# Attention heads in two halves of the array: 48 contraction rows per head, alternating score matmuls, rows stored in six slots

### What is the reference?

```python
# layer 0
xn = _layernorm(x)
x = x + _L0_attn_ref(xn, w_qkv, w_out) + _L0_ffn_ref(xn, ...)   # causal attention; 8 experts, the best 2 gated
# layer 1
xn = _layernorm(x)
x = x + _L1_attn_ref(xn, ...) + _L1_ffn_ref(xn, ...)            # window of 32 keys; FP4-quantised feed-forward
# attention of either layer, per batch and head
scores = jnp.einsum('bhqd,bhkd->bhqk', q, k) * scale            # d = 8
weights = softmax(scores + mask)
out = jnp.einsum('bhqk,bhkd->bhqd', weights, v)
```

### What does the change do?

A head's score contracts over 6 products of parts (6 slots of 8 rows, 48 rows; 51 with the maximum) where 9 stood before; the products mid*lo, lo*mid and lo*lo are no longer computed. Two of a step's four heads lie at partitions 0 to 50 of the ring, two at 64 to 114. By-query and by-key matmuls of one fill are issued alternately, from different halves. The DRAM copy holds all six slots of q and of k (q and k once each per part before), in the order in which the ring reads them; a load is 4 transfers of 48 rows of 2 KB (2 transfers of 72 rows of 4 KB before), and the maxima go in 2 transfers instead of 1. The wait for the maxima stands ahead of the by-query matmuls of the first fill. The last fill(s) of a step and the hidden and probability buffers are laid out accordingly.

```diff
-KR = KP * KP * C
+NS = 6
+KR = NS * C
 KM = KR + KP
+JH = P // 2
+PAIR = HG // 2
+SLOTS = {"q": (slice(0, 3), slice(3, 6, 2), slice(4, 5)), "k": (slice(2, 5), slice(1, 6, 4), slice(0, 1))}
...
-    for h in range(0, HG, 2):
-        for g in (h, h + 1):
-            fills.append(Fill([(g, tile(3), 0, wide[3])], (P, 3 if by_query else 0, 1, 1),
-                              [(0, 1, wide[3], 3, g)]))
...
+    sides = (0, 1) if by_query else (1, 0)
+    for r in range(PAIR):
+        for h in (PAIR * j + r for j in sides):
+            fills.append(Fill([(h, tile(3), 0, wide[3])], (P, 3 if by_query else 0, 1, 1),
+                              [(0, 1, wide[3], 3, h)]))
...
-                    if sm == "q":
-                        for p in range(KP):
-                            sp.dma_start(qb[:, p], parts_of(n, b)[:, 0, p]).then_inc(s("q_stored" + ab, n), 16)
-                    else:
-                        sp.dma_start(kb.rearrange("p c h t -> (c h) p t"),
-                                     parts_of(n, b)[:, 1]).then_inc(s("k_stored" + ab, n), 16)
+                    for p, at in enumerate(SLOTS[sm]):
+                        slots = len(range(NS)[at])
+                        sp.dma_start(to[:, at], parts_of(n, b)[:, i, p].unsqueeze(1).to_broadcast([P, slots, T])
+                                     ).then_inc(s(sm + "_stored" + ab, n), 16)
...
-                stored(n, it, k, "q")
-                sp.dma_start(q_ring[0:KR, r], qb.unsqueeze(0).to_broadcast([KP, KP * C, HG, T])
-                             ).then_inc(s(f"qk_loaded{r}", n), 16)
-                stored(n, it, k, "k")
-                sp.dma_start(k_ring[0:KR, r], kb.unsqueeze(1).to_broadcast([KP * C, KP, HG, T])
-                             ).then_inc(s(f"qk_loaded{r}", n), 16)
+                for m, ring, rows in (("q", q_ring, q_rows), ("k", k_ring, k_rows)):
+                    stored(n, it, k, m)
+                    for j in range(2):
+                        g = 2 * (k % CH) + j
+                        sp.dma_start(ring[JH * j:JH * j + KR, r],
+                                     rows[n][bass.ds(batch, 1), :, :, g].rearrange("b s c r t -> (b s c) r t")
+                                     ).then_inc(s(f"qk_loaded{r}", n), 16)
...
-                        sp.dma_start(q_ring[KR:KM, r], m_rows[:, (k + 1) % 2, :]).then_inc(s(f"m_loaded{r}", n), 16)
+                        for j in range(2):
+                            sp.dma_start(q_ring[JH * j + KR:JH * j + KM, r],
+                                         m_rows[KP * PAIR * j:KP * PAIR * (j + 1), (k + 1) % 2, :]
+                                         ).then_inc(s(f"m_loaded{r}", n), 16)
...
+                    for i in range(max(len(fill1.blocks), len(fill2.blocks))):
+                        if ahead and i < len(fill1.blocks):
+                            h, t, at, w = fill1.blocks[i]
+                            lo, hi = JH * (h // PAIR), P * (t + 1)
+                            pe.matmul(bank1[:, at:at + w], q_ring[lo:lo + KR, r1, h % PAIR, P * t:P * (t + 1)],
+                                      k_ring[lo:lo + KR, r1, h % PAIR, hi - w:hi], start=(i == 0), stop=False,
+                                      skip_group_check=True)
+                        if now and i < len(fill2.blocks):
+                            h, t, at, w = fill2.blocks[i]
+                            lo = JH * (h // PAIR)
+                            pe.matmul(bank2[:, at:at + w], k_ring[lo:lo + KM, r2, h % PAIR, P * t:P * (t + 1)],
+                                      q_ring[lo:lo + KM, r2, h % PAIR, P * t:P * t + w], start=(i == 0), stop=False,
+                                      skip_group_check=True)
...
                     for f in range(nf):
-                        if alive(it, k, 2):
-                            by_query(it, k + 2, f)
-                        if alive(it, k, 0):
-                            if f == 0:
-                                pe.wait_ge(s(f"m_loaded{k % RING}", n), 16 * (it + k // RING + 1))
-                            by_key(it, k, f)
+                        if f == 0 and alive(it, k, 0):
+                            pe.wait_ge(s(f"m_loaded{k % RING}", n), 32 * (it + k // RING + 1))
+                        scores(it, k, f)
```

More of the change, by code:

```diff
@@ L40 @@
 UP_FREE, ROWS_FREE, DOWN_FREE = UPB, 2, TB + 1
-STORED = {"q": 16 * KP, "k": 16}
+STORED = {"q": 16 * KP, "k": 16 * KP}
 LN_STEPS = TB + 18
 GUESS = 0x5F3759DF
-PBANKS, PB1 = 10, 5
+PBANKS = 10
 class Fill:
@@ L61, in causal_fills, with window_fills @@
     tile = (lambda t: t) if by_query else (lambda t: TB - 1 - t)
-    for h in range(0, HG, 2):
-        for g in (h, h + 1):
-            fills.append(Fill([(g, tile(3), 0, wide[3])], (P, 3 if by_query else 0, 1, 1),
-                              [(0, 1, wide[3], 3, g)]))
-            fills.append(Fill([(g, tile(2), 0, wide[2]), (g, tile(0), wide[2], wide[0])],
-                              (P, 2, 2, 1) if by_query else (P, 0, 2, 3),
-                              [(0, 1, wide[2], 2, g), (wide[2], 1, wide[0], 0, g)]))
-        fills.append(Fill([(h, tile(1), 0, wide[1]), (h + 1, tile(1), wide[1], wide[1])],
-                          (P, 1 if by_query else 0, 2, 2), [(0, 2, wide[1], 1, h)]))
+    sides = (0, 1) if by_query else (1, 0)
[3 more added lines that the diff above has]
+                              [(0, 1, wide[3], 3, h)]))
+        for h in (PAIR * j + r for j in sides):
+            fills.append(Fill([(h, tile(2), 0, wide[2]), (h, tile(0), wide[2], wide[0])],
+                              (P, 2, 2, 1) if by_query else (P, 0, 2, 3),
+                              [(0, 1, wide[2], 2, h), (wide[2], 1, wide[0], 0, h)]))
+        if r == 0:
+            for h in (PAIR * j for j in sides):
+                fills.append(Fill([(h, tile(1), 0, wide[1]), (h + 1, tile(1), wide[1], wide[1])],
+                                  (P, 1 if by_query else 0, 2, 2), [(0, 2, wide[1], 1, h)]))
+    return fills
+def window_fills(by_query):
+    fills = []
+    sides = (0, 1) if by_query else (1, 0)
+    wide = P + WIN
+    for r in range(PAIR):
+        for h in (PAIR * j + r for j in sides):
+            tiles = range(1, TB) if by_query else range(TB - 1)
+            fills.append(Fill([(h, t, wide * i, wide) for i, t in enumerate(tiles)], (wide, 0, TB - 1, 1),
+                              [(0, TB - 1, wide, 1, h)]))
+    for h in (PAIR * j for j in sides):
+        last = 0 if by_query else TB - 1
+        fills.append(Fill([(h + r, last, P * r, P) for r in range(PAIR)], (P, 0, PAIR, 1), [(0, PAIR, P, 0, h)]))
     return fills
@@ L84, in kernel_body @@
         NQ = TB * I
-        q_rows = [nc.dram_tensor(f"q_rows{n}", [B, C, KP, H, T], BF16).ap() for n in range(2)]
-        k_rows = [nc.dram_tensor(f"k_rows{n}", [B, KP, C, H, T], BF16).ap() for n in range(2)]
+        q_rows, k_rows = ([nc.dram_tensor(f"{m}_rows{n}", [B, NS, C, 2 * CH, PAIR, T], BF16).ap() for n in range(2)]
+                          for m in "qk")
         x = sb("x", [P, NT, D])
@@ L125, in kernel_body @@
         gates_t = [xt[0:E], xn[0:E].rearrange("p t d -> p (t d)")]
-        q_ring = sb("q_ring", [P, RING, HG, T], BF16)
-        k_ring = sb("k_ring", [P, RING, HG, T], BF16)
+        q_ring = sb("q_ring", [P, RING, PAIR, T], BF16)
+        k_ring = sb("k_ring", [P, RING, PAIR, T], BF16)
+        hidden = sb("hidden", [P, NQ])
         v_aug = sb("v_aug", [P, 2, TB, HG, 32])
@@ L130, in kernel_body @@
         mxf = sb("mxf", [P, 3, TB, HG])
-        mxp = sb("mxp", [P, 2, TB, KP, HG], BF16)
+        mxp = sb("mxp", [P, 2, TB, 2, KP, PAIR], BF16)
         m_rows = sb("m_rows", [KP * HG, 2, T], BF16)
@@ L137, in kernel_body @@
         wd_t = sb("wd_t", [P, 3, D])
-        arena_own = 2 * PB1 * 512
-        probs = [[arena[:, w * i:w * (i + 1)] for i in range(2)] for w in (PBANKS, PB1)]
         flat = arena[:, :, :].rearrange("p a b -> p (a b)")
@@ L144, in cut, with prob @@
             return flat[:, at:at + n]
+        p1 = [causal_fills(True), window_fills(True)]
+        p2 = [causal_fills(False), window_fills(False)]
+        W1 = P + WIN
+        prob_at = [[sum(x.width for x in fills[:f]) for f in range(len(fills) + 1)] for fills in p2]
+        arena_own = 2 * prob_at[1][-1]
+        def prob(n, k, f, at, w):
+            return cut(k % 2 * prob_at[n][-1] + prob_at[n][f] + at, w)
         own = cut(arena_own, 2 * PBANKS * 512 - arena_own)
@@ L162, in hidden_of @@
                 return wdn[:].rearrange("p u d -> p (u d)")[:, 0:NQ]
-            return q_ring[:, 2:4].rearrange("p r h t -> p (r h t)").bitcast(F32)[:, 0:NQ]
+            return hidden[:]
         xns = [xn[:]] + [cut(i * T, T).rearrange("p (t d) -> p t d", d=D) for i in range(B - 1)]
@@ L227, in kernel_body @@
             s(name)
[L229 to L236, removed]
         S1 = ps[0:2]
@@ L357, in store_rows @@
             def store_rows(n, b):
```

(64 more changed lines are left out.)

4 lines of the change are left out of this document (2 added, 2 removed).

### Where does the old version spend its time?

The page is one execution under the profiler, slowest core; times in us unless marked ns, Lnnn a source line. Parts: engine busy times, 40 slices in busy tenths (PEclk is TensorE's granted clock), DMA queues, the critical chain, the costliest instruction groups (busy, mean ns, idle before and its releaser), DMA issues.

```text
span 683.0 us, 13951 instructions
## 1 busy us (share of the span) xinstructions
PE 611.9 (90%) x4745; PEld 435.5 (64%) x4745; DVE 404.5 (59%) x922; ACT 317.2 (46%) x546; POOL 97.5 (14%) x325
## 2 busy tenths in 40 slices
PE   2284899999999989999999999999995886998996
PEld 2271345555555456899988998998894553655554
DVE  7946678777777312511838564854667669455542
ACT  1051245656666731453556456344731363444453
POOL 8600112112112100000000000000001212223220
PEclk9985579999999995999999999999997996999999
DMA  6025412122121010000001000000021112222202
GB/s 224 0 76 187 169 53 61 49 69 63 46 68 36 3 33 1 1 1 0 1 1 48 1 0 23 23 0 0 23 92 35 50 59 81 74 72 80 87 13 62
DMA packets 18662, 33.58 MB, mean 49 GB/s; under 512 B 1656, under 2 KB 13760, under 8 KB 18368
## 3 DMA queue, kind: packets, MB, share of 16 engines
q1 hardware_dynamic: 18624, 33.08, 15.2%
HBM read 25.34 MB, written 7.34 MB: 48 GB/s over the span
## 4 chain that ended last, share of the span: by engine, by line
PE 76%; DVE 11%; DMA 6%; ACT 3%; issue 2%; SPq 1%; DVEq 0%; ACTq 0%
PE bank L1368 17%; PE bank L1258 8%; PE bank L1224 8%; PE bank L1211 7%; PE bank L1240 7%; DMA k_ring<-k_rows 5%; PE bank L1358 4%; PE bank L1360 4%; PE bank L1359 4%; PE bank L1172 3%; PE bank L1331 2%; PE bank L1144 2%; DVE mx L971 2%; PE bank L1329 1%; DVE rs L718 1%
## 5 line engine op out<-in xcount | busy, mean ns | idle before, releaser
L971 DVE TENSOR_REDUCE mx<-bank 128x3 f32<-128x480 f32 (+4 forms) x304 | 163.1, 568 | 78.8 <-PE bank L1211 74.0
L634 ACT ACTIVATE arena<-bank 128x512 f32<-128x512 f32 (+1 forms) x240 | 139.6, 590 | 113.4 <-PE bank L1211 110.5
L1224 PE MATMUL bank<-k_ring,q_ring 72*128 72x160 bf16 (+4 forms) x512 | 102.2, 290 | 30.1 <-DMA k_ring<-k_rows 14.9
L1368 PEld LDWEIGHTS bank<-wdn,arena 128*128 128x128 f32 x1024 | 119.2, 192 | 3.5
L1368 PE MATMUL bank<-wdn,arena 128*128 128x128 f32 x1024 | 119.9, 275 | 0.0
L681 ACT ACTIVATE arena<-bank,b_up 128x512 f32<-128x512 f32 x128 | 84.6, 689 | 61.9 <-PE bank L1360 61.7
L1240 PE MATMUL bank<-q_ring,k_ring 75*128 75x160 bf16 (+4 forms) x512 | 94.5, 273 | 2.8 <-ACT arena L634 2.1
L1224 PEld LDWEIGHTS bank<-k_ring,q_ring 72*128 72x128 bf16 x512 | 38.6, 103 | 90.1 <-DVE mx L971 44.8
L1258 PE MATMUL bank<-arena,v_aug 128*32 128x160 f32 (+4 forms) x1024 | 78.5, 384 | 0.9 <-ACT arena L634 0.8
L1211 PE MATMUL bank<-mask_q,identb 128*128 128x256 bf16 (+3 forms) x240 | 76.5, 319 | 0.0
L1054 DVE SCALAR_TENSOR_TENSOR x<-bank,gates,x 128x128 f32 (+1 forms) x128 | 37.6, 349 | 65.7 <-PE bank L1368 63.9
(11 more groups left out here) (191 smaller groups left out, 724.4 us busy)
## 6 DMA issues: line engine op xcount, KB each, us to landing
q_ring<-q_rows SPq DMA_DIRECT2D x32, 288.0 KB
k_ring<-k_rows SPq DMA_DIRECT2D x32, 288.0 KB
wdn<-in_w_up SPq DMA_DIRECT2D x1, 2048.0 KB, 8.9
wdn<-in_w_down SPq DMA_DIRECT2D x1, 2048.0 KB, 8.2
q_rows<-parts SPq DMA_DIRECT2D x15, 128.0 KB
k_rows<-parts SPq DMA_DIRECT2D x5, 384.0 KB, 2.6
q_rows<-arena SPq DMA_DIRECT2D x9, 128.0 KB
k_rows<-arena SPq DMA_DIRECT2D x3, 384.0 KB, 7.0
```

The source lines that it names most:

```text
L634: act.activation(probs[n][k % 2][:, f, 0:w], banks[(k * nf + f) % len(banks)][:, 0:w], ACT.Exp, scale=SCALE).then_inc(s("exped", n), 1)
L971: ins = dve.tensor_reduce(dst, bank[:, at:at + count * w].rearrange("p (a w) -> p a w", w=w), AX_X, ALU.max)
L1224: pe.matmul(bank[:, at:at + w], q_ring[0:KR, r, h, P * t:P * (t + 1)], k_ring[0:KR, r, h, hi - w:hi], start=(i == 0), stop=False, skip_gro ...
L1368: ins = pe.matmul(ps[4 + e % 2][:, t * D:(t + 1) * D], arena[:, (e % 2) * UT + u, t * P:(t + 1) * P], wdn[:, e * UT + u], start=(u == 0), ...
```

### How fast was the old version?

| | before |
|---|---|
| median of 3 runs (lowest, highest) | 681.56 us (676.16, 688.03) |
| profiled execution, its span | 683.0 us |
| busy: PE / DVE / ACT / POOL | 611.9 / 404.5 / 317.2 / 97.5 us |
| chain that ended last: PE / DVE / DMA / ACT | 76% / 11% / 6% / 3% |
| score matmuls by query, L1224: busy, mean of one | 102.2 us, 290 ns |
| score matmuls by key, L1240 | 94.5 us, 273 ns |
| mask matmuls, L1211, by query and by key | 76.5 and 72.3 us |
| value matmuls, L1258 | 78.5 us |
| row maxima on VectorE, L971 | 163.1 us, 568 ns |
| DMA: moved, mean rate | 33.58 MB, 49 GB/s |

### What happened to the run time?

Run time went up by 1.4%.

The changed kernel takes 689.33 us (median of 4 runs, 687.20 to 694.48) against 680.72 us (676.16 to 688.03) before, in runs of the same chip: 1.0143 of the time before, 95% interval 1.008 to 1.0207. It is slower, clear of the noise, by less than 2%; 656 us, 640 to 673, had been forecast. The profiled execution has a span of 689.2 us against 683.0.

The account below looks back on a forecast made before the run. The prediction took TensorE to set the time in layer 0's steady attention, with VectorE close behind after the change. It summed 681.6 - 18 - 2 - 8 + 2 = 656 us, between 640 and 673.

Parts of the forecast that it names:

- about 20 were forecast: Layer 0 attention: 1.5 us saved in each of twelve steady steps, 18 us, and 2 in the filling and draining steps.
- 2.2 us (1.7 with imperfect overlap): Layer 0 steady step: score matmuls of different halves run together, saving about 2.2 us if fully overlapped, 1.7 if imperfectly.
- 1.5 after other limits: Layer 0 steady step: VectorE's 7.6 us plus waits for its two banks leave 1.5 us saved per step.
- forecast steps of 8.7 us: Layer 0: steady steps expected at 8.7 us instead of 10.20, with TensorE near 8.3 and VectorE at 7.6 plus bank waits.
- counted columns only: Score matmuls: columns set the time, so fewer contraction rows alone save nothing; a 512-column matmul holds the array 0.22 us.
- its rival, The strongest way to the other side: All 32 steps: halves don't overlap, extra issues and earlier maxima wait cost 0.4 us each; about 690 us; slower given 0.05.
- 8 were to be won, less 2 for the maxima: Layer 1: half a microsecond saved in each of 16 steps, 8 us, against 2 us for the maxima's second transfer.
- loads of 96 KB would no longer end the late steps of layer 1: Layer 1: loads, two thirds of the bytes and better spread, no longer end steps; counted within the 8 us.
- 2 had been given to the filling and draining steps together: Layer 0 filling and draining steps: 2 us saved, after more DMA issues take part of it back.
- 2 us aside for that transfer: Second transfer of the maxima: up to 0.8 us of issue ahead of a 2.17 us landing, costing 2 us where it ends a step.

### Why was the prediction wrong?

The forecast was 656 us, mainly from score matmuls of two halves of the array running together. They do run together, and the kernel became 1.4% slower all the same (689.3 us against 680.7). By the stretches of the two profiled executions, layer 0 gives 5.1 us where about 20 were forecast, nearly all of it at the start and not in the steady steps, and layer 1 takes 11.4 where 6 were to be won.

**The main cause: going between half and full height exposes a weight load.** The forecast took 2.2 us (1.7 with imperfect overlap) off a steady step of 10.20 us in layer 0, and 1.5 after other limits. The step fell by 0.16, to 10.04. The overlap itself came as forecast: added up from the starts of the matmuls in both traces, it takes 2.2 us off a step. But 1.3 us come back at the mask matmuls, which contract over all 128 rows and stand behind the scores of every fill, and 0.6 in waits for banks.

Before, a 512-column by-query matmul, its mask matmul, a by-key matmul, its mask matmul and the next fill stood 0.22, 0.06, 0.22 and 0.05 us apart: every weight load was hidden behind the matmul ahead. In the changed kernel both score matmuls start together, but the mask matmul starts 0.32 us behind them instead of 0.22, and a fill that follows at once starts 0.15 us behind the second mask matmul instead of 0.05. So such a fill takes 0.54 us (166.76 to 167.30 us in the trace), against 0.56 before (173.41 to 173.97 us). The record of the loads shows the same: the weights of the by-query mask were loaded 0.22 us ahead of their matmul before, under the running scores, and in the changed kernel only 0.31 us behind the start of the scores, together with their matmul. With the masks applied by matmuls of the scores' own 64 rows, leaving out the causal and most of the window mask, the load again ran under the scores, the mask followed after 0.22 us and the next fill after 0.06, the step took 9.44 us instead of 10.04, and the kernel 671.8 us, 2.1% below the kernel before (ratio 0.9792, 0.9734 to 0.985), where the change stood 1.4% above it. That kernel gains on one more account: its two mask matmuls also run together, which is worth 0.9 us in a step; so its time doesn't measure the exposed loads, the distances do. And even it stays above the forecast steps of 8.7 us: TensorE waited for banks of VectorE for 6.3 of 50 us in it.

The step of the forecast that failed is the one that counted columns only and let the mask matmuls stay as they were: it put nothing down for the weight loads between a half-height pair and a full-height mask, which took 1.3 us of a step.

The Trainium skill has a rule on such loads: "TensorE: Matmul & The Clock Gate", section "Part 3: Packing small matmuls — row/col tiling", says that a weight load overlaps running matmuls only if it goes to another row group. A full-height load shares rows with both halves, and by that rule it would wait, as it does. But the traces contradict the rule in two other places: the full-height loads of the kernel before were hidden behind full-height matmuls, and the 64-row mask load was hidden while the score matmul of its own rows ran (the load at 147.83 us, the scores at 147.82, the mask at 148.04). A shared row group alone does not expose a load; here it takes a change of the shape of the part in use. The width counts as well: in the kernel before, the value matmuls and those that turn the maxima, whose weights are 32 and 12 columns wide, start 0.15 us behind a 128-column mask matmul too, where a score of full width starts after 0.05. Whether a load can't run beside another shape, or the array has first to finish what it has, no run here tells apart.

**The order of issue has a price of its own.** To pair the passes, both banks are waited for ahead of the first matmul, and the by-query mask stands behind the by-key scores, so that VectorE gets its banks later and gives them back later. The forecast priced only the earlier wait for the maxima, and that only in its rival. In the kernel before with this order alone, where nothing can overlap, a steady step of layer 0 took 10.50 us instead of 10.20, a late one of layer 1 7.92 instead of 7.50, and the kernel was 1.1% slower (ratio 1.0114, 1.0068 to 1.0159). The 0.3 us in layer 0 are one wait per step for a by-query bank. The changed kernel has two such waits in a step.

**Layer 1 lost 11.4 us where 8 were to be won, less 2 for the maxima, and 9.8 of them lie where the last feed-forward batch is interleaved.** The forecast missed that a step of layer 1 now has six fills instead of five. The kernel before with the sixth fill alone lost 9.6 us in the same stretch (102.3 us against 92.7) and none in its late steps, and was 0.8% slower. The by-query passes have two banks: two fills fit behind the point in a step where VectorE turns to its quantisation, and the third waits until it comes back. TensorE stood still for 3.8 us there (3.5 in the changed kernel), with the transposes that the feed-forward work needs behind it. With that point put one fill later, the stretch came back to 96.5 us, and in the changed kernel from 102.6 to 99.0; the whole-kernel times were too scattered to show it. Why a sixth fill is there at all no run shows; the Trainium skill, "TensorEngine Tiling (Array Packing)", section "Gotcha 1: PSUM Pressure", says that different row tiles cannot access one PSUM bank at the same time, and by that the four heads of the old last fill, which lie in both halves, could not share a bank.

**The transfers: right on the loads, and the chain moved on.** The forecast said that loads of 96 KB would no longer end the late steps of layer 1. They land in 2.3 us (a load of 288 KB stood in the chain for 7.25), and the first one stood in the chain for 2.51 us instead of 9.84; the start of the kernel is 5.3 us shorter, where 2 had been given to the filling and draining steps together. But the late steps stayed at 7.47 us (7.50 before), because turn, copy, issue and landing of the maxima (0.73 and 1.88 us of it for issue and landing) took the place of the loads. With the second of the two transfers issued by ScalarE they took 7.10 us; the issue then stood ahead of ScalarE's own exponential. The forecast had set 2 us aside for that transfer and counted the gain of the loads besides; it did not see that with the loads gone the maxima would set the step. The steps at the end, where no by-query work is left to pair with, lost 1.8 us in layer 1 and 1.6 with the drain in layer 0.

**The strongest way to the other side was the wrong one, with nearly the right time.** It said 690 us because the halves would not overlap. They overlap; the time came from elsewhere, and that the number is near the measured 689.3 us is chance.

What stays open: why a load waits at a change of shape; how much of the bank waits of the changed kernel comes from the coupled order and how much from TensorE filling banks faster, since the coupled order was not undone in it; and the rest of what the sixth fill costs, 4 of the 9.6 us.

### What carries over to other kernels?

When matmuls are packed into parts of the array, look at what stands between the packed pairs: a full-height matmul between two pairs exposed a weight load at either side of it here, 0.10 us each time, together about as much as a pair of 512 columns gains (0.22 us). A gain per pair has to be booked against the changes of shape per pair. And count the buffers behind a point where another engine goes off to other work: one more fill than there are banks turns that work into idle time here.

### What did the runs show that had not been expected?

The granted clock goes to one half in the projection between the attention of layer 0 and the experts, at a point that differs between executions, with TensorE recorded as busy throughout at that moment. Windows of 5 us of the kernel before and of the kernel with the order alone (after the busy times: granted clock, DMA share, GB/s):

```profile
251.00:256.00 5.00, 5.00 (x29) 3.74 (x29) 0.69 (x1) 1.06 (x2) 0.00 (x0) 0.99 0.00 0
256.00:261.00 5.00, 5.00 (x18) 3.42 (x18) 0.69 (x1) 1.18 (x2) 0.00 (x0) 0.50 0.02 3
```
```profile
251.00:256.00 5.00, 5.00 (x30) 3.62 (x29) 0.69 (x1) 1.60 (x4) 0.00 (x0) 1.00 0.00 0
256.00:261.00 5.00, 5.00 (x30) 3.62 (x29) 0.69 (x1) 1.06 (x2) 0.00 (x0) 1.00 0.01 3
```

1.00 is the level of 2.4 GHz, 0.50 that of 1.2. The stretch from the last values of layer 0 to the experts' first sums took 36.7 us in the first and 32.1 us in the second, and 39.7 us in others: 7.6 us of the whole time, more than most of the effects looked for here. What sets the moment was not looked into.

Also not expected: the kernel whose masks stay in the half of their scores is faster than the kernel before although it has all other costs of the change, the sixth fill, the coupled order and the two transfers of the maxima. Its masks of 64 rows overlap too, and this gain of 0.9 us in a step of layer 0 had not been counted in any forecast.
